# Attention and mixture of experts on one core: gathers one tile further ahead, a drain left out, the last output product cut by chunks, and tile owners from one product

### Which function is being tuned?

```python
def layer_norm(v, g, b): return (v - mean(v)) * rsqrt(var(v) + 1e-5) * g + b
# x, ctx: (8, 256, 256); 8 heads of 64; INNER = 512
def xattn(ctx, lat):                # lat = layernorm(x)
    xn, ln = layer_norm(ctx, gx, bx), layer_norm(lat, gl, bl)
    q = heads(ln @ Wq) * 64 ** -0.5
    k = concat(rope(heads(xn @ Wk)), heads(ln @ Wk))     # 512 keys for each batch
    v = concat(heads(xn @ Wv), heads(ln @ Wv))
    return merge(softmax(q @ k.T) @ v) @ Wo
def ffn(xf):                        # 2048 tokens, 8 experts, FF = 1024
    scores = xf @ Wr + br
    w = softmax of the two highest scores, 0 for the other six experts
    y[e] = gelu_tanh(xf @ W1[e] + b1[e]) @ W2[e] + b2[e]
    return sum over e of w[:, e] * y[e]
x = x + xattn(ctx, layernorm(x))
x = x + ffn(layernorm(x))
```

### What does the change do?

- Feed-forward: after the copy of gate weights in keep_g there is no drain; gather_x waits on the semaphore of that copy instead. Inside the loop, the copy of tile w + 3 and the gather of tile w + 5 stand ahead of the scatter of tile w, where the copy of w + 2 and the gather of w + 4 stood.
- Output product: the two units WO0 and WO1 become one, WO, that fills a whole bank for both query tiles, chunk by chunk, with a wait for each chunk. The transposition and scaling of the fourth chunk (R3) move from the turn after to the end of the same turn, and the add and the statistics of both tiles follow.
- Tables of tile owners: seventeen small VectorE instructions on the counts of each expert give way to a flag for each of 128 (expert, tile) slots, one product with a triangular matrix that numbers the flags, one instruction that places them, and one product that yields each tile's expert. TensorE's product of the lists waits only for the lists.
- ScalarE evaluates a gelu on a scratch tile after the last exponential.
- The steps in PLAN, TASKS, SPLITS_AT and LATE_STEPS are others.

```diff
 PLAN = {
-    "R3": (1.25, 1.75, 1.0), "WO0": (2.75, None, 3.0), "WO1": (4.0, None, 4.75), "V2": (0.5, 1.25, None),
-    "V3": (1.0, 2.0, None), "LS": (3.5, None, 3.0), "TX": (5.25, 5.0, None), "TC": (5.75, 6.75, None),
-    "Q0": (6.75, 6.75, 6.5), "Q1": (8.25, 8.75, 9.5), "L0": (9.0, 9.0, 9.75), "L1": (9.75, 10.0, 10.25),
-    "X0": (11.25, 13.0, 11.75), "X1": (12.5, 13.25, 12.75), "X2": (12.75, 13.75, 14.0), "X3": (13.5, 16.5, 14.0),
-    "V0": (15.75, 15.25, None), "V1": (16.25, None, 17.25), "R0": (6.25, 6.25, 6.75), "R1": (10.25, 10.0, 11.5),
-    "R2": (14.5, 14.25, 16.5), "RX": (10.5, 11.0, None), "RS": (11.75, None, 12.0), "GT": (16.5, None, 18.75)}
+    "R3": (18.5, 18.75, 19.75), "WO": (2.75, None, 4.5), "V2": (1.0, 1.75, None), "V3": (1.5, 1.5, None),
+    "LS": (3.0, None, 2.5), "TX": (5.25, 5.0, None), "TC": (5.75, 6.75, None), "Q0": (7.25, 7.25, 7.0),
+    "Q1": (8.25, 8.75, 9.5), "L0": (9.0, 9.0, 9.75), "L1": (9.75, 10.0, 10.5), "X0": (10.75, 12.5, 11.5),
+    "X1": (12.5, 13.25, 12.75), "X2": (12.75, 14.0, 14.0), "X3": (15.0, 16.75, 14.75), "V0": (15.75, 17.0, None),
+    "V1": (16.25, None, 17.25), "R0": (6.25, 6.25, 6.75), "R1": (10.25, 10.0, 11.0), "R2": (14.25, 13.75, 16.25),
+    "RX": (10.5, 11.0, None), "RS": (12.0, None, 12.25), "GT": (16.5, None, 18.75)}
 LATE_PLAN = dict(PLAN, **{
-    "RX": (9.5, 9.5, None), "RS": (13.25, None, 12.75), "GT": (17.5, None, 18.5)})
+    "RX": (9.75, 9.75, None), "RS": (13.25, None, 12.75), "GT": (18.5, None, 18.5)})
 TASKS = {
-    "stats": 0.75, "xhat": 3.0, "route": 5.0, "xn": 7.25,
-    "gap": 12.0, "weigh": 16.0, "sums": 5.5}
+    "stats": 1.25, "xhat": 2.5, "route": 5.0, "xn": 9.25,
+    "gap": 12.25, "weigh": 15.5, "sums": 4.75}
 LATE_TASKS = dict(TASKS, **{
-    "route": 6.75, "xn": 8.5, "gap": 14.5, "weigh": 14.5})
-SPLITS_AT = [2.5, 12.0]
+    "route": 6.5, "xn": 8.5, "gap": 14.5, "weigh": 15.25})
+SPLITS_AT = [3.0, 13.0]
+LATE_STEPS = [1.75, 4.75, 7.75, 8.0, 8.75, 9.75, 10.75, 11.75, 11.75, 12.0, 12.75, 14.5, 16.25, 17.75, 18.75, 18.75]
 VALUES = ["V2", "V3"]
 NEXT = ["TX", "TC", "Q0", "Q1", "L0", "L1", "X0", "X1", "X2", "X3", "V0", "V1"]
-SUMS = ["R0", "R1", "R2"]
-OUT = ["R3", "WO0", "WO1"]
+SUMS = ["R0", "R1", "R2", "R3"]
+OUT = ["WO"]
 ROUTE = ["RX", "RS", "GT"]
...
 LAST_AT = planned(LATE_PLAN, VALUES, LISTED, OUT, SUMS, ROUTE)
-TAIL_AT = [(u, 0) for u in ("R3", "LS", "WO0", "WO1", "RX", "RS", "GT", "LZ")]
+TAIL_AT = [(u, 0) for u in ("WO", "LS", "RX", "RS", "GT", "LZ")]
...
 
     def evacuated_at(self, s, engine):
 
-        return [u for u in sorted(self.units, key=self.index) if self.plan()[u][engine] == s]
+        late = self.previous() if self.has_prev else None
+        spilt = [(late, u) for u in late.units if late.plan()[u][engine] == s + LAST_STEP] if late else []
+        return spilt + [(self, u) for u in sorted(self.units, key=self.index) if self.plan()[u][engine] == s]
 
...
     if t.has_next:
         it, j = divmod(t.b - 1, 2)
         return [(1 + it, 2 * j + n) for n, at in enumerate(SPLITS_AT) if at == s]
-    return [split for at, split in zip(LATE_STEPS, LATE_SPLITS) if at + 0.75 == s]
+    return [split for at, split in zip(LATE_STEPS, LATE_SPLITS) if at == s]
 
...
+        prefix = proj[tail_turn().bank("GT")][:, 0:1]
...
             def gather_x(w):
                 if w >= 2:
                     pool.wait_ge(xt_filled, 2 + w - 1)
+                    pool.wait_ge(g_kept, w - 1)
                 G.indirect_dma_start(out=xg[w % 2], out_offset=None, in_=xrows,
                                      in_offset=bass.IndirectOffsetOnAxis(ap=xids[:, w:w + 1], axis=0)).then_inc(x_gathered[w % 2], 16)
 
@@ -599,7 +598,6 @@
 
                 pool.wait_ge(x_gathered[w % 2], 16 * (w // 2 + 1))
                 G.tensor_copy(gkeep[:, w], xg[w % 2][:, D:]).then_inc(g_kept, 1)
-                pool.drain()
...
             pool.wait_ge(ids_ready, 1)
             for w in range(2):
                 gather_x(w)
-            for w in range(2):
+            for w in range(3):
                 keep_g(w)
                 gather_x(w + 2)
             pool.wait_ge(stored, 16 * (B + 1))
             for w in range(WORK):
-                if w + 2 < WORK:
-                    keep_g(w + 2)
-                if w + 4 < AHEAD:
-                    gather_x(w + 4)
+                if w + 3 < WORK:
+                    keep_g(w + 3)
+                if w + 5 < AHEAD:
+                    gather_x(w + 5)
                 scatter_y(w)
...
                     exp_gap(tail_turn())
+                    nc.scalar.activation(scratch[:], gap[:], ACT.Gelu_apprx_tanh)
 
             def xt_out(i, nth):
                 act.wait_ge(xt_filled, 2 + nth)
                 nc.scalar.activation(xgT[i], psX[i].rearrange("p (s c n) -> p s c n", s=2, c=KC), ACT.Copy).then_inc(xt_ready, 1)
...
-            act.wait_ge(tables_ready, 1)
 
             def gelu(w, i):
                 for half in range(2):
@@ -775,6 +773,7 @@
 
             xt_out(0, 1)
             xt_out(1, 2)
+            act.wait_ge(tables_ready, 1)
...
                 dve.drain()
+                if t.b == B:
+                    V.tensor_tensor(mine[:], own, carry[:], ALU.mult)
+                    dve.drain()
+                    V.tensor_reduce(count[:], mine[:], AX.X, ALU.add)
+                    dve.drain()
+                    V.tensor_tensor(active[:], nth, count[:], ALU.is_lt)
+                    V.tensor_tensor(active16[:], nth, count[:], ALU.is_lt).then_inc(active_ready, 1)
                 V.tensor_reduce(place[:], gk[:], AX.X, ALU.add)
...
-                    of = t.b - (c == IC - 1)
+                    of = t.b
...
-                elif u[:2] == "WO":
-                    tile = x_all[:, QT * (t.b - 1) + int(u[2]), :]
-                    freed(t, u, V.tensor_tensor(tile, bank[:, 0:D], tile, ALU.add))
+                elif u == "WO":
+                    tiles = x_all[:, QT * (t.b - 1):QT * t.b, :]
+                    freed(t, u, V.tensor_tensor(tiles, bank[:].rearrange("p (q d) -> p q d", q=QT), tiles, ALU.add))
...
                     turn(t, 2 * t.b + 1, 2 * t.b + 2)
             turn(last_turn(), None, 2 * B - 1)
             t = tail_turn()
-            evacuate(t, "R3")
+            evacuate(last_turn(), "R3")
+            evacuate(t, "WO")
+            dve.drain()
+            for q in range(QT):
+                stats_route(t.b - 1, q)
             evacuate(t, "LS")
-            for q in range(QT):
-                evacuate(t, f"WO{q}")
-                dve.drain()
-                stats_route(t.b - 1, q)
             xn_route(t.b - 1, 2 * B)
             evacuate(t, "RS")
             weigh(t)
             evacuate(t, "GT")
-
-            by_tile, by_work = [P, E, TOKENS // P], [P, AHEAD, E]
-            dve.drain()
-            V.tensor_tensor(ntile_c, carry[:].unsqueeze(2).to_broadcast(by_tile),
...
-            dve.drain()
-            V.tensor_reduce(mycol[:], mine, AX.X, ALU.add)
-            dve.drain()
-            V.tensor_tensor(wecol[:], nth, mycol[:, 1:2], ALU.is_lt)
-            V.scalar_tensor_tensor(wscol[:], nth, 1.0, mycol[:, 0:1], ALU.add, ALU.add)
-            dve.drain()
-            V.tensor_tensor(wscol[:], wscol[:], wecol[:], ALU.mult)
-            dve.drain()
-            V.tensor_scalar(wscol[:], wscol[:], -1.0, None, ALU.add)
-            dve.drain()
-            V.tensor_scalar(wcol[:], works, wscol[:], None, ALU.is_equal)
+            dve.wait_ge(prefix_ready, 1)
+            V.tensor_scalar(wcol[:], works, prefix, active[:], ALU.is_equal, ALU.mult)
             evacuate(t, "LZ")
             dve.drain().then_inc(listed_ready, 1)
 
-            V.tensor_tensor(wcmp, ends[:].unsqueeze(1).to_broadcast(by_work),
-                            works.unsqueeze(2).to_broadcast(by_work), ALU.is_le)
-            dve.drain()
-            V.tensor_reduce(we[:], wcmp, AX.X, ALU.add)
-            dve.drain()
-            V.tensor_scalar(we[:], we[:], float(E - 1), None, ALU.min)
-            dve.drain()
-            V.tensor_copy(etab[:], we[:])
-            dve.drain().then_inc(tables_ready, 1)
             def fetch_w1(w, i):
...
 
             dve.wait_ge(lists_turned, 1)
+            V.tensor_copy(etab[0:1], psX32[0:1, AHEAD:2 * AHEAD])
             V.tensor_scalar(zerof, psX32[:, 0:AHEAD], 0.0, padcol, ALU.is_equal, ALU.mult)
             dve.drain()
             V.scalar_tensor_tensor(xids, psX32[:, 0:AHEAD], -1.0, zerof, ALU.add, ALU.add)
             dve.drain().then_inc(ids_ready, 1)
+            dve.sem_inc(tables_ready, 1)
...
-                    of = t.b - (c == IC - 1)
+                    of = t.b
...
-                elif u[:2] == "WO":
-                    q = int(u[2])
-                    pe.wait_ge(o_ready, IC * t.b)
+                elif u == "WO":
                     for c in range(IC):
-                        last = mm(bank[:, 0:D], oT[:, c, q * P:(q + 1) * P], wo[:, c], start=(c == 0), stop=(c == IC - 1))
```

(85 more changed lines are left out.)

### What does the profiler show before the change?

The page is one execution under the profiler, slowest core; times in us unless marked ns, Lnnn a source line. Parts: engine busy times, 40 slices in busy tenths (PEclk is TensorE's granted clock), DMA queues, the critical chain, the costliest instruction groups (busy, mean ns, idle before and its releaser), DMA issues.

```text
span 727.5 us, 18532 instructions
## 1 busy us (share of the span) xinstructions
PE 622.4 (86%) x6318; PEld 485.1 (67%) x6319; DVE 467.0 (64%) x1129; ACT 407.0 (56%) x998; POOL 204.2 (28%) x243
## 2 busy tenths in 40 slices
PE   1979989999999999999997552699998998989985
PEld 0647667576675776767764441588787887878874
DVE  4658568868688687686877756455555455455551
ACT  3387576675765766657667720454455444554552
POOL 2221211201312112013100000344445444454453
PEclk9999999999999999999998755799999999999999
DMA  8501010011011100110265110122222222222222
GB/s 280 175 30 59 1 60 29 2 59 31 1 59 31 59 30 2 60 31 1 59 204 173 60 58 30 37 33 43 37 43 44 37 37 44 43 37 43 37 44 29
DMA packets 32323, 39.55 MB, mean 54 GB/s; under 512 B 5904, under 2 KB 28256, under 8 KB 32256
## 3 DMA queue, kind: packets, MB, share of 16 engines
q1 hardware_dynamic: 23328, 27.71, 11.7%
q0 software_dynamic: 7584, 10.66, 9.0%
q10 hardware_dynamic: 1360, 0.53, 0.3%
HBM read 29.51 MB, written 9.64 MB: 54 GB/s over the span
## 4 chain that ended last, share of the span: by engine, by line
issue 58%; POOLq 15%; PE 12%; DMA 9%; POOL 1%; ACT 1%; DVE 1%; ACTq 0%; DVEq 0%; SPq 0%
DMA early<-xrows,wcol 8%; PE psO L1303 7%; POOLq L602 4%; POOLq L558 4%; POOLq L534 2%; POOLq L551 2%; PE psS L1290 1%; POOL early L601 1%; POOLq L564 1%; PE proj L1278 1%; ACT early L774 1%; PE proj L1303 1%; PE psO L1299 1%; POOLq L537 1%; DMA tables<-in_tables 1%
## 5 line engine op out<-in xcount | busy, mean ns | idle before, releaser
L1132 PE MATMUL proj<-weights 128*128 128x256 f16 (+1 forms) x960 | 139.2, 297 | 3.7 <-POOL weights L553 3.7
L719 ACT ACTIVATE early<-psS,negmax 128x512 f32<-128x512 f32 x128 | 88.0, 687 | 65.4 <-DVE negmax L988 65.1
L1132 PEld LDWEIGHTS proj<-weights 128*128 128x128 f16 x960 | 91.1, 99 | 42.8 <-issue 12.3
L1107 DVE TENSOR_SCALAR early<-early 128x512 f16<-128x512 f32 x78 | 35.5, 455 | 102.2 <-ACT early L765 98.7
L714 ACT ACTIVATE early<-psT 128x512 f32<-128x512 f32 x128 | 76.5, 597 | 43.9 <-PE psT L1232 41.4
L1232 PE MATMUL psT<-tables,early 128*128 128x128 f32 x512 | 82.1, 284 | 7.5 <-ACT early L714 7.5
L1290 PE MATMUL psS<-early 128*128 128x128 f16 x1416 | 86.8, 221 | 0.0
L988 DVE TENSOR_REDUCE negmax<-psS 128x1 f32<-128x512 f32 x128 | 82.0, 682 | 4.9 <-PE psS L1221 4.6
L1290 PEld LDWEIGHTS psS<-early 128*128 128x128 f16 x1416 | 83.4, 99 | 1.1
L765 ACT ACTIVATE early<-psS,b1cur 128x128 f32<-128x128 f32 x236 | 67.3, 370 | 28.8 <-PE psS L1290 28.7
L1232 PEld LDWEIGHTS psT<-tables,early 128*128 128x128 f32 x512 | 58.7, 143 | 29.9 <-issue 19.8
(11 more groups left out here) (157 smaller groups left out, 950.6 us busy)
## 6 DMA issues: line engine op xcount, KB each, us to landing
stage<-in_W SPq DMA_DIRECT2D x24, 512.0 KB, 3.7
weights<-in_W SPq DMA_DIRECT2D x4, 1024.0 KB, 6.7
xrows<-xhl SPq DMA_DIRECT2D x8, 256.0 KB, 2.2
out<-x_all SPq DMA_DIRECT2D x8, 256.0 KB, 2.6
x_all<-in_x SPq DMA_DIRECT2D x1, 1792.0 KB, 10.3
weights<-in_ctx SPq DMA_DIRECT2D x1, 1792.0 KB, 14.8
weights<-in_Wkv SPq DMA_DIRECT2D x2, 512.0 KB, 6.5
early<-xrows,wcol POOLq DMA_INDIRECT x41, 3.0
```

The source lines that it names most:

```text
L719: nc.scalar.activation(p[:, s % PB], psS[s % SB][:], ACT.Exp, bias=negmax[:, s:s + 1], accum_out=rowsum[:, t.parity, q, hh:hh + 1]).then_i ...
L1132: last = mm(out, left[:, a, c], right[:, b, c], start=(n == 0 and c == 0), stop=(n == 2 and c == KC - 1))
```

### How long did it take before?

| | us |
|---|---|
| median of 3 runs | 730.98 (730.4 to 731.52) |
| the profiled execution, its own time | 729.56 |
| its span | 727.5 |
| PE, DVE, ACT, POOL busy | 622.4, 467.0, 407.0, 204.2 |

### What happened to the run time?

Faster: a run takes 4.2% less time than it did.

The changed kernel takes 699.51 us (median, 699.1 to 701.58), the kernel before 730.69 us beside it: a ratio of 0.9578, 95% interval 0.9557 to 0.9600. It is faster by 31 us. The profiled execution took 699.22 us and has a span of 697.3 us, 30.2 less than before.

What follows compares the result with a forecast made beforehand. The prediction took TensorE to set the feed-forward's pace, waiting on late gathered rows, and the tail to be one chain. Its terms: 731 - 20 - 3.7 - 3.3 - 1 - 1 = 702 us, range 696 to 709.

Steps and rivals of the forecast that it cites:

- main claim: Feed-forward: with the gather ahead of the scatter and no drain, rows land early and both TensorE waits go, minus 20 us.
- two terms of 1 us: Table load of 1.28 us leaving the path, minus 1; new steps of the attention turns, minus 1 with an error of 4.
- both waits: Feed-forward, every second tile: TensorE waits for gathered rows, 12.4 us, and starts the next product late, 8.3 us, in 240 us.
- The term of the feed-forward: Both TensorE waits go: 20.7 us in 36 tiles is 22 in 39, of which 20 us were counted.
- the rival: GpSimd's queue: the 2.5 us pause is the gather's own; 6.3 us a tile, minus 14, so 708; chance 3 in 10.
- The tail: Stretch ahead of the feed-forward, taken as one chain where cuts count in full: minus 3.7, minus 3.3 and minus 1 us.
- three cuts: In the tail: output product minus 3.7 us, product of the lists sooner after the counts minus 3.3, table load minus 1.
- The output product: Tail: after the fourth chunk's scaling only a quarter of 6.05 us, 1.5, runs; first tile's statistics lose overlap: minus 3.7.
- The tile owners: Tail: from the first instruction on the counts to the product of the lists, 5.3 us become about 2: minus 3.3.
- The table load: Tail: the table load of 1.28 us leaves the path, minus 1 us.
- The attention turns: New steps touch stretches where TensorE is busy 77 of 80 us: minus 1 us, with an error of 4.
- Its rival: Attention: new steps lengthen every turn by some 3.7 us, over eight turns eating the whole gain, ending at 732; no separate chance.

### Why was the prediction right?

The prediction was 702 us, in a range of 696 to 709; measured were 699.51. Its main claim held. The feed-forward was taken for too little, the longer end was not in the sum, and two terms of 1 us gave nothing. The first two errors work against each other (7.3 us more gained, 4.1 lost), so it is in part luck that the total came within 3 us.

**The main cause: the feed-forward, 27.3 us of 30.2.** The prediction said that TensorE waits in every second tile for gathered rows and then starts the product down late, and that the gather ahead of the scatter and no drain end both waits. They did: from the first product down to the last one the time fell from 246.33 to 219.03 us, from 13.2 us for two tiles to 5.84 us for each, and a kernel with these two edits alone shows the same 219.01 us. That kernel took 707.15 us where the kernel before took 730.03. The prediction also said that the rows land some microseconds before they are wanted: a gather's rows are transposed 9.66 us after its start and land 3.9 us after it, so they are there 5.8 us ahead.

**The term of the feed-forward was mis-sized: 20 said, 27.3 measured.** The step that failed was to count only the idle time in TensorE's own rows, 12.4 and 8.3 us. In the stretch of 246.4 us that holds these products, matmuls were busy 224.9 and weight loads 199.7 us; after, 219.2 and 200.1 of 219.2. The busy time of the matmuls fell by 5.7 us although the same products ran: their ends are modelled, and part of the lost time lay inside the busy rows. The weight loads' row shows it all: its idle time fell from 46.7 to 19.1 us, by 27.6. The same two waits, read before the change in the row of the weight loads, from 480 to 720 us, come to 27.1 us and not to 20.7 (total us, times, longest us):

```profile
PEld proj L1278 <- DMA early<-xrows,wcol: 15.5, 18, 1.2
PEld psO L1299 <- issue: 11.6, 19, 0.7
```

The Trainium skill, "Trainium Kernel Development and Optimization", section Performance Expectations, calls matmul busy time a bad metric for how close a kernel is to its limit, and the busy share of weight loads a good one; this trace agrees.

**Both edits are needed.** The prediction took the pause of 2.5 us on GpSimd between copy and gather for the drain and gave 3 in 10 to the rival that it is the gather's own. It was mostly the drain's: with a wait on the copy's semaphore in its place the pause is 0.76 us. But the gather's issue grows from 1.1 to 2.1 us, so from the start of the copy to the end of the gather it takes 4.06 us where it took 4.7, and most of what the drain had cost is not gained on this queue. With the drain taken out alone the kernel took 719.06 us; with the gather one tile further ahead alone 723.31 us, as GpSimd's round of scatter, copy, pause and gather then takes 6.5 us on average: TensorE keeps to 5.84 us for the first fifteen tiles or so, until the tiles gathered ahead are used up, and takes 6.5 to 6.6 us from there on; with both, that round fits into 5.84 us and TensorE's products follow each other without a gap. 11.0 and 6.7 us alone become 22.9 together. The kernel with the lead alone also shows what the rival described: the pause stays and the gather is moved ahead. The rival said 6.3 us a tile and 14 us less; the tile took 6.5 to 6.6 in the end, and the feed-forward 10.4 us less. Its 14 us came from a tile of 6.7 us before (240/36), where 246.33 us for 38 tiles make 6.5.

**What the drain costs.** Not a fixed price: 0.15 us with no transfer in flight, but with an indirect DMA in flight the gather started 2.37 us after the end of a copy of 0.20 us and 1.56 us after the end of one of 0.52 us, both 3.55 to 3.60 us after the start of the gather before. With a wait for the scatter's landing in place of the drain the gather started 4.08 us after the scatter, against 4.7 with a drain, and the kernel took 699.82 us. That wait costs nothing here, but only just, as GpSimd's round is 5.83 us with it and a tile 5.84; the 0.6 us more of a drain, with a longer issue behind them, make it 6.5. What the drain waits for beyond the landing stays open.

**Left out of the sum: the end, +4.1 us.** From the start of the last product down to the end 10.34 us passed before and 14.42 after; the kernels without drains took 14.2 to 14.5 us, and that with the drain kept and all the rest changed 10.2. Of the 4.1 us, 3.1 lie behind the start of the last scatter (7.6 us to the end, against 4.5) and 0.9 between the last two scatters (5.45 us apart, against 4.56). The program lets a scatter start only when the one before has landed, which took 3.8 us in both; the last one started 0.8 us after that landing before and 1.7 us after it now. One drain after the last copy made the 7.6 us 4.45 again, held the queue for 6.99 us on the way and left the whole time at 699.12 us: counted from the first product down, 1.9 of the 3.1 us were lost again, and the rest is within the spread of the runs. The cost belongs to the drains that are gone; its mechanism isn't shown.

**The tail: 8 said, 7.1 measured.** The prediction took the tail for one chain in which each cut counts in full, and two of its three cuts did: with the gathers as before and the rest changed the kernel took 722.98 us, 7.05 less. The output product gave 3.5 us, with 3.7 forecast: the last step of the statistics began 7.67 us after the scaling of the fourth chunk before (429.27 to 436.94) and 4.20 after (429.37 to 433.57), and the four products left behind the scaling took 2.1 us and not 1.5. The 1.5 was a quarter of 6.05 us, and in those 6.05 us the granted clock rose from 0.50 to 1.00 of 2.4 GHz, at 434.5 us, while the four ran at 0.50 throughout: 0.52 us each, where twelve of the same products took 0.24 each at 1.00. The tile owners gave 3.7 us, with 3.3 forecast. The table load of 1.28 us did leave the path, and nothing was gained by it, with 1 forecast: the first product up ran 5.04 us where it had run 4.22, which gave most of it back. Before, the granted clock stood at 0.50, the lower level of 1.2 GHz, from 440 to 460 us, where TensorE was busy 3.7 of 20 us. It rose to 1.00 some 3 us after this product had begun (462.45, risen by 465.5); after the change it rose only some 4.6 us after the start (455.54, risen by 460.5), so that nearly the whole product ran at the lower level. That fits the 0.8 us, but no run changed the clock alone.

**The attention turns: 1 said, 0 measured.** The scaling of the fourth chunk of the last turn began at 429.27 before and at 429.37 after. Its rival, that new steps lengthen each turn, didn't come about.

### What carries over to other kernels?

An engine that isn't busiest can set the pace by the order of its queue: look for a product that waits for rows once in two tiles, follow the transfer back through everything that stands ahead of it in that queue, and put what is needed later behind what is needed sooner. A longer lead alone only delays the loss when the queue's own round is longer than the tile: here it was used up after some fifteen tiles. A drain behind an indirect DMA waits for more than the instruction that it is meant for; a semaphore on that instruction does the same work for less. To size what TensorE loses, compare the idle time of its weight loads with that of an undisturbed tile, not only the idle time of its matmuls.

### What did the runs show of the hardware?

- A drain on GpSimd took 0.15 us with nothing in flight; behind an indirect DMA it let the next gather start 3.5 to 3.6 us after the start of a gather (of 1.0 us of issue; copies of 0.20 and 0.52 us between) and 4.5 to 4.8 us after the start of a scatter (copies of 1.0 to 1.35 us between). A single drain behind 75 indirect DMAs without one held the queue for 6.99 us. A gather landed 3.0 us after its start, of which 1.0 was its issue, so 2.0 us after the issue. The Trainium skill, "DMA: Bandwidth & Descriptors", section Anatomy of one DMA, puts the fixed cost of a DMA on this path at about 2.0 us, most of it the receipt of the last write. The 2.0 us of the trace, the transfer of the data included, are close to it; what they are spent on no trace shows.
- The copy of 8 elements a partition on GpSimd took 0.20 us while VectorE was idle and 1.19 us in the loop, where it starts together with VectorE's conversions; the gather's issue took 0.97 us ahead of the loop and 2.11 us in it, over VectorE's copy of 4096 elements, and ended 0.12 us after that copy. Over all the traces the issue grew with the time that it shared with this copy: 1.0 to 1.13 us with none of it, 1.44 with 0.57 us, 1.80 with 0.92 and, with three exceptions in 139, 2.0 to 2.13 with the whole 1.23. The Trainium skill, "GPSIMD Engine Reference", section Specifications, says that GpSimd shares its SBUF interfaces with VectorE, with contention when VectorE's instruction is in a 2-port mode or has two SBUF inputs. These rows fit that, though no trace shows the mode of VectorE's copy, and no run here took VectorE's work away.
- Without drains the program ends 3 us later after its last scatter than with them (7.4 to 7.7 us after its start, 4.4 to 4.6 with them).
